# Scores of a linear-attention kernel: odd chunks on the neighbouring column tile and the other PSUM bank

## Chip, cores and metric

The kernel runs on all 8 cores of one Trainium2 chip. Each core works on two of the 16 sequences, and all cores hold the same weights. The metric is the device time in microseconds (us) of the slowest core. In the names below, PE is TensorE, DVE is VectorE, ACT is ScalarE, POOL is GpSimd and SP is SyncE; PEld is the weight load of TensorE.

## What is computed

Two layers follow each other, each on a layer-normed input and added back to it. The first is causal linear attention with 16 heads of 16 features, worked out in chunks; the second is a gated feed-forward layer.

```python
x = x + attn(layernorm(x));  x = x + ffn(layernorm(x))
# attn, per head
phi_q, phi_k = elu(q) + 1, elu(k) + 1
attn  = einsum('bnihk,bnjhk->bnhij', phi_q, phi_k) * tril   # the scores of one chunk
intra = einsum('bnhij,bnjhv->bnihv', attn, v)
inter = einsum('bnchk,bnhkv->bnchv', phi_q, prefix of sum(phi_k v))
y = (inter + intra) / clip(z_inter + z_intra, 1e-6)
out = y @ W_o.T
# ffn: sigmoid(xr @ W_r.T) * (relu(xk @ W_k.T)**2 @ W_v.T), xr and xk mix x with the token before
```

## The kernel before, in words

A core's 2048 tokens are worked on in 8 macros of 256 tokens. A macro m is two tiles (t = 0, 1) of 128 tokens, and a tile is 4 chunks (c) of 32 tokens. The number n = 2m + t counts tiles. The kernel writes out the order of each engine by hand; there is no scheduler. Semaphores tie the engines together, and each engine works through its list in order.

`scores(m, t)` makes the 32x32 score blocks of a tile. There is a matmul for each chunk c, each half of the features blk (2) and each slot (4 slots: two heads that share 32 partitions), so 32 of them in the program. Each contracts over 32 partitions (`rows`, the rows of its slot) and writes 32 partitions by 64 columns (two heads, told apart by the masked copies in `q_par`). Row tile and column tile of the array are both the slot's, so four tiles of the array, those on its diagonal, are in use. The plain fp32 matmuls show as two machine matmuls each, so the trace has 64 for one call. The scores of tile t go to bank t of the two in `bank_scores`.

`mask_scores(m, t)` (DVE, line 559) multiplies them with the causal mask into `probs`. `attend(m, t)` (PE, lines 876 and 888) multiplies `probs` with `v_pair` and `q_par` with `state`, and signals `pe_y`. `v_pair` holds the values laid out by slot: the 32 partitions of slot s hold the keys of the heads in slot s, zeros elsewhere. `values_for_pairs` (ACT, line 394) fills it with 16 copies per macro, each from the 32 partitions of a chunk to those of a slot. `ones_columns` (DVE, lines 505 and 507) sets once, in each of the two buffers, the columns of ones that give the denominator; ACT waits for `ONES` signals of it in the first two macros.

The order of the PE in the steady loop, for macro i, is: `queries(i)`, `attend(i-1, 0)`, `ffn_keys(i-2)`, `attend(i-1, 1)`, `keys(i)`, `values(i)`, `turn_y(i-1)`, `ffn_gate(i-2)`, `turn_keys(i)`, `project_out(i-1)`, `scores(i, 0)`, `state_products(i, 0)`, `turn_x(i+1)`, `ffn_values(i-2)`, `turn_x2(i-1)`, `scores(i, 1)`, `state_products(i, 1)`. Helpers hide the call, so by lines: 740 is a projection by feature (queries or keys), 749 one by token (values, or `project_out` where it writes `bank_y`), 757 `ffn_keys`, 764 `ffn_gate` or `ffn_values`, 826 and 832 `state_products`, 898 `turn_y`, 917 `turn_x2`.

ACT, from `turn_y`, does `round_y` (404), `values_for_state` (387), `keys_by_token` (372), `half_sigmoid` (436), `values_for_pairs` (394), `round_x` (356), `keep_x2T`. DVE, from `project_out`, does `residual1` (605), `statistics2`, `mask_scores(i, 0)`, `keep_state(i, 0)` (572), `normal2` (619), and then, from `round_x`, `rest_x` (542), `gate` (647), `time_shift` (626), `mix` (637), `mask_scores(i, 1)`, `keep_state(i, 1)`, `mix`, `normalise(i, 0)` (582 to 588). `attend(i, 1)` waits for the last of these, as its output takes the place of `attend(i, 0)` in `bank_y`. After the last macro there is a tail: `attend(7, 0)`, `attend(7, 1)`, `turn_y(7)`, `ffn_keys(6)` and the rest.

Of the kernel before, what the change touches and what calls it, by code (L numbers as in the profile page):

```python
# [28 lines left out]
P = 128  # L29
HEADS = 16  # L30
DH = 16
VW = DH + 1
PAIRS = HEADS // 2
CHUNK = 32
SLOTS = P // (2 * DH)
CHUNKS = P // CHUNK
TILES = 2
# [7 lines left out]
def build(nc, x, w_q, w_k, w_v, w_o, f_r, f_k, f_v, mu_r, mu_k, out):  # L45
    B, T, D = x.shape
    KB = D // P
# [8 lines left out]
    with ctx:  # L56
        def sb(name, shape, dt=F32):
            return ctx.enter_context(nc.sbuf_tensor(name, shape, dt))
# [7 lines left out]
        causal = sb("causal", [P, CHUNK])  # L66
# [31 lines left out]
        phi_k = sb("phi_k", [P, KB, MACRO])  # L98
        q_par = sb("q_par", [P, 2, KB, CHUNKS * TILES, 2, CHUNK])
# [3 lines left out]
        v_pair = sb("v_pair", [P, 2, CHUNKS, TILES, KB, 2, SLOTS, VW])  # L103

        k_par = sb("k_par", [P, 2, 2, TILES, D])
        probs = sb("probs", [P, TILES, CHUNKS, KB, 2, CHUNK])
        state = sb("state", [P, STATES, KB, CHUNKS, SLOTS * VW])
        den = sb("den", [P, TILES, HEADS])
        rden = sb("rden", [P, TILES, HEADS])
# [24 lines left out]
        bank_scores = ctx.enter_context(nc.psum_tensor("bank_scores", [P, 2, 512], F32))  # L134
# [28 lines left out]
        v_ones = sem("v_ones")  # L163
# [67 lines left out]
        out_ready = sem("out_ready")  # L231

        CONSTS = 4 + SLOTS
        ONES = CHUNKS + SLOTS
        COPIES = CHUNKS + CHUNKS * SLOTS

        def live(m):

# [99 lines left out]
        def _(act):  # L338
# [50 lines left out]
            def values_for_pairs(m, chunks):  # L389

                pairs = ps_v.rearrange("p t (b s r d) -> p (t b) s r d", s=SLOTS, r=2, d=DH)
                for c in chunks:
                    for slot in range(SLOTS):
                        a.activation(  # L394
                            v_pair[slot * CHUNK:(slot + 1) * CHUNK, m % 2, c].rearrange(
                                "p t b r s w -> p (t b) r s w")[:, :, :, slot, 0:DH],
                            pairs[c * CHUNK:(c + 1) * CHUNK, :, slot], ACT.Copy).then_inc(v_ready, 1)

# [72 lines left out]
        def _(dve):  # L471
            v = nc.vector
# [28 lines left out]
            def ones_columns(n):  # L501

                dve.wait_ge(v_zeroed, 3 * (n + 1))
                for c in range(CHUNKS):
                    v.memset(v_state[0:(c + 1) * CHUNK, n, :, c, :, DH:VW], 1.0).then_inc(v_ones, 1)
                for slot in range(SLOTS):
                    v.memset(v_pair[slot * CHUNK:(slot + 1) * CHUNK, n, :, :, :, :, slot, DH:VW]
                             .rearrange("p c t b r w -> p (c t b r) w"), 1.0).then_inc(v_ones, 1)

            def statistics(src, stats, signal):  # L510

# [41 lines left out]
            def mask_scores(m, t):  # L553

                n = TILES * m + t
                dve.wait_ge(pe_scores, n + 1)
                if n >= 2:
                    dve.wait_ge(pe_y, n - 1)
                v.tensor_tensor(probs[:, t].rearrange("p c b r q -> p (c b r) q"),
                                bank_scores[:, t].rearrange("p (g q) -> p g q", q=CHUNK),  # L560
                                causal[:, :].unsqueeze(1).to_broadcast([P, HEADS, CHUNK]),
                                ALU.mult).then_inc(probs_ready, 1)

            def keep_state(m, t):
# [151 lines left out]
        def _(pe):  # L716
# [121 lines left out]
            def scores(m, t):  # L838

                n = TILES * m + t  # L840
                if t == 0:
                    pe.wait_ge(phi_k_ready, m + 1)
                    pe.wait_ge(q_par_ready, m + 1)
                if n >= 2:
                    pe.wait_ge(probs_ready, n - 1)
                for c in range(CHUNKS):
                    for blk in range(KB):
                        for slot in range(SLOTS):
                            rows = slice(slot * CHUNK, (slot + 1) * CHUNK)
                            at = (c * KB + blk) * 2 * CHUNK  # L850
                            first = (t * CHUNKS + c) * CHUNK
                            last = mm(bank_scores[rows, t, at:at + 2 * CHUNK],  # L852
                                      phi_k[rows, blk, first:first + CHUNK],
                                      q_par[rows, m % 2, blk, t * CHUNKS + c].rearrange("p r q -> p (r q)"),
                                      start=True, stop=True)
                last.then_inc(pe_scores, 1)

            def attend(m, t):
# [11 lines left out]
                for half in range(2):  # L870
                    for blk in range(KB):
                        for low in range(2):
                            for par in range(2):
                                c, g = 2 * half + low, half * PAIRS + SLOTS * blk
                                rows = slice((2 * low + par) * CHUNK, (2 * low + par + 1) * CHUNK)
                                mm(ps_y[n][rows, g:g + SLOTS], probs[:, t, c, blk, par],
                                   v_pair[:, m % 2, c, t, blk, par],
                                   start=half == 0 and blk == 0, stop=False, skip_group_check=True)
                pe.wait_ge(state_ready, n + 1)
# [154 lines left out]
```

## Time and profile before

| what | value |
|---|---|
| time, median of 3 runs | 204.93 us (204.76 to 204.93) |
| the profiled execution's own time | 204.88 us |
| its span, slowest core (all cores) | 203.1 us (201.8 to 203.1) |
| PE busy | 177.2 us, 87% |
| DVE busy | 137.7 us, 68% |
| ACT busy | 104.6 us, 51% |
| POOL busy | 47.8 us, 24% |
| score matmuls (line 852) | 17.5 us, 1024 of them |

The span runs from the first to the last instruction of a core; the time of the execution is 1.8 us longer than the slowest span. A busy share is a mean over stages that have different limits, so it does not tell by itself what a faster piece of work is worth; for that one follows what each engine waits for. A macro in the steady part takes 20.3 us, by the distance of two like rows of the trace.

### The profile page before, as it was taken

To read this page: it belongs to the slowest core of one execution; us is meant where nothing else is said; L and a number is where in the kernel's file an instruction comes from. 1 tells how busy PE (TensorE), PEld (TensorE's weight loads), DVE (VectorE), ACT (ScalarE), POOL (GpSimd) and SP (SyncE) were. 2 spreads that over 40 slices of the span, in tenths; PEclk is the share of its full clock that TensorE was granted. 3 is DMA by queue.
4 is the path that set the end of the run, shared out by engine and by line. 5 is a ranking of instruction groups with operands and counts; after the bars stand their busy time and mean duration, and the time that the engine had idled before them with its cause. 6 is when DMAs were issued, how large, how long until landed. Compare 5 with 4: busy or idle time off the path is not lost. (4 is left out here: it accounts for less than half of the span.)

```text
span 203.1 us, 7411 instructions; the slowest of 8 cores (201.8 to 203.1 us)
## 1 busy us (share of the span) xinstructions
PE 177.2 (87%) x3224; PEld 155.1 (76%) x3224; DVE 137.7 (68%) x332; ACT 104.6 (51%) x272; POOL 47.8 (24%) x48
## 2 busy tenths in 40 slices
PE   0469667999999998999899989998999899778981
PEld 0269566898889887988797879887988797667861
DVE  4875873657793789478947894789578628744702
ACT  2224755269428942894289428942894289113130
POOL 2903900311050134013401340134113301201200
PEclk9999999999999999999999999999999999969999
DMA  5970000001000012001300130010000000100101
GB/s 140 203 225 0 0 5 3 3 2 58 3 0 3 3 40 70 2 3 37 73 0 5 36 74 0 3 36 24 0 3 33 25 0 6 55 3 0 52 0 52
DMA packets 6832, 6.50 MB, mean 32 GB/s; under 512 B 912, under 2 KB 6800, under 8 KB 6800
## 3 DMA queue, kind: packets, MB, share of 16 engines
q1 hardware_dynamic: 6800, 6.03, 10.9%
q8 instruction: 25, 0.41, 0.8%
q14 instruction: 7, 0.06, 0.1%
HBM read 3.93 MB, written 2.10 MB: 30 GB/s over the span
## 5 line engine op out<-in xcount | busy, mean ns | idle before, releaser
L394 ACT ACTIVATE v_pair<-bank 32x128 f32<-32x128 f32 x128 | 34.9, 273 | 2.9
L294 POOL TENSOR_TENSOR rstd<-ve,minus_half 128x2 f32<-128x2 f32 x16 | 11.1, 695 | 68.5 <-DVE ve L522 67.8
L301 POOL TENSOR_TENSOR q_par<-phi_q,par_mask 128x1024 f32<-128x1024 f32 x8 | 15.1, 1894 | 50.3 <-DVE phi_q L550 50.3
L605 DVE TENSOR_TENSOR x<-x_sb,bank_y 128x512 f32<-128x512 f32 x8 | 5.5, 688 | 18.5 <-PE bank_y L749 18.5
L852 PE MATMUL bank_scores<-q_par,phi_k 32*32 32x64 f32 x1024 | 17.5, 216 | 0.0
L757 PE MATMUL bank<-xk,f_t 128*128 128x256 f32 x64 | 16.9, 411 | 0.3 <-DVE xk L637 0.3
L740 PE MATMUL bank<-xT_hi,w_hi 128*128 128x256 f32 x64 | 15.3, 322 | 1.8 <-DVE xT_lo L542 1.8
L852 PEld LDWEIGHTS bank_scores<-q_par,phi_k 32*32 32x32 f32 x1024 | 14.9, 105 | 2.4 <-issue 1.2
L764 PE MATMUL bank<-f_t,act_k 128*128 128x256 f32 x64 | 15.4, 383 | 1.6 <-ACT tanh_r L436 1.6
L313 POOL TENSOR_TENSOR out_sb<-gated,x 128x512 f32<-128x512 f32 x7 | 10.9, 1557 | 23.5 <-DVE gated L647 23.5
L387 ACT ACTIVATE v_state<-bank 32x512 f32<-32x512 f32 (+3 forms) x32 | 16.1, 576 | 0.1
L536 DVE TENSOR_SCALAR xn<-x_sb,mv,rstd 128x256 f32<-128x256 f32 x16 | 14.5, 948 | 1.7 <-POOL rstd L294 1.7
L764 PE MATMUL bank<-f_t,xr 128*128 128x256 f32 x64 | 15.1, 379 | 0.0
L363 ACT ACTIVATE q_relu<-bank 128x512 f32<-128x512 f32 x8 | 4.8, 598 | 19.7 <-PE bank L740 19.7
L363 ACT ACTIVATE k_relu<-bank 128x512 f32<-128x512 f32 x8 | 4.8, 600 | 19.1 <-PE bank L740 19.1
L422 ACT ACTIVATE relu_k<-bank 128x512 f32<-128x512 f32 x8 | 4.8, 597 | 19.1 <-PE bank L757 19.1
L764 PEld LDWEIGHTS bank<-f_t,act_k 128*128 128x128 f32 x64 | 11.5, 190 | 3.8 <-issue 2.5
L757 PEld LDWEIGHTS bank<-xk,f_t 128*128 128x128 f32 x64 | 12.4, 204 | 2.5 <-DVE xk L637 0.5
L542 DVE TENSOR_TENSOR xT_lo<-bank,xT_hi 128x512 fp32r<-128x512 f32 x8 | 5.5, 692 | 12.7 <-ACT xT_hi L356 12.7
L740 PEld LDWEIGHTS bank<-xT_hi,w_hi 128*128 128x128 f32 x64 | 10.6, 205 | 4.3 <-issue 2.3
L740 PE MATMUL bank<-xT_lo,w_hi 128*128 128x256 f32 x64 | 13.6, 296 | 0.0
L740 PE MATMUL bank<-xT_hi,w_lo 128*128 128x256 f32 x64 | 13.5, 294 | 0.0
(120 smaller groups left out, 422.7 us busy)
## 6 DMA issues: line engine op xcount, KB each, us to landing
x_sb<-in_L_attn_x_dram SPq DMA_DIRECT2D x8, 256.0 KB, 4.8
out_dram<-out_sb SPq DMA_DIRECT2D x8, 256.0 KB, 2.5
w_nat<-in_L_attn_W_q_dram SPq DMA_DIRECT2D x1, 256.0 KB, 4.3
w_nat<-in_L_attn_W_k_dram SPq DMA_DIRECT2D x1, 256.0 KB, 5.7
w_nat<-in_L_attn_W_v_dram SPq DMA_DIRECT2D x1, 256.0 KB, 6.9
w_nat<-in_L_attn_W_o_dram SPq DMA_DIRECT2D x1, 256.0 KB, 8.0
w_nat<-in_L_ffn_W_r_dram SPq DMA_DIRECT2D x1, 256.0 KB, 8.3
w_nat<-in_L_ffn_W_k_dram SPq DMA_DIRECT2D x1, 256.0 KB, 8.5
```

Source lines behind the costliest of these rows:

```text
L294: g.tensor_tensor(out[:, :], ve[:, :], minus_half[:, :], ALU.pow).then_inc(signal, 1)
L301: g.tensor_tensor(q_par[:, m % 2].rearrange("p b g r q -> p (b g) r q"), phi_q[:, :, :].rearrange("p b (g q) -> p (b g) q", q=CHUNK).unsqu ...
L313: g.tensor_tensor(out_sb[:, m % 2], gated[:, :], x2[:, m % 2], ALU.add).then_inc(out_ready, 1)
L363: a.activation(relu[:, :], ps, ACT.Relu).then_inc(signal, 1)
L387: a.activation(v_state[rows, m % 2, :, c, :, 0:DH], heads[rows], ACT.Copy).then_inc(v_ready, 1)
L394: a.activation(v_pair[slot * CHUNK:(slot + 1) * CHUNK, m % 2, c].rearrange("p t b r s w -> p (t b) r s w")[:, :, :, slot, 0:DH], pairs[c * ...
L536: v.tensor_scalar(xn1[:, t], x_sb[:, m % 4, t], mv1[:, t, 0:1], rstd1[:, t:t + 1], ALU.subtract, ALU.mult).then_inc(xn1_ready, 1)
L542: v.tensor_tensor(xT_lo[:, :], ps_xT, xT_hi[:, :].bitcast(F32), ALU.subtract).then_inc(xT_lo_ready, 1)
L740: last = mm(ps[:, m], w[:, n, c, m * P:(m + 1) * P], o[:, c], start=j == 0, stop=j == len(parts) - 1)
L757: last = mm(ps[:, m], w[:, c, m * P:(m + 1) * P], x_t[:, c], start=c == 0, stop=c == KB - 1)
L764: last = mm(ps[:, t], x_t[:, c, t * P:(t + 1) * P], w[:, c], start=c == 0, stop=c == KB - 1)
L852: last = mm(bank_scores[rows, t, at:at + 2 * CHUNK], phi_k[rows, blk, first:first + CHUNK], q_par[rows, m % 2, blk, t * CHUNKS + c].rearra ...
```

## The change

The matmuls of a call are issued in another order: chunks c = 2·high and c = 2·high + 1 (`low` = 0, 1) alternate for each slot. The even chunk keeps the array tile (slot, slot). The odd one goes to the tile of the same rows and of the next columns, (slot, slot + 1), modulo 4. Even chunks write to bank 0 of `bank_scores`, odd ones to bank 1, and tile t uses half t of each bank. `probs` and `v_pair` follow this layout. `mask_scores` reads halves of two banks in one instruction. `ones_columns` needs two memsets per slot in place of one. As both tiles t now use both banks, `scores` waits for the mask of the tile before (n - 1), where it waited for that of tile n - 2.

```diff
-        probs = sb("probs", [P, TILES, CHUNKS, KB, 2, CHUNK])
+        probs = sb("probs", [P, TILES, 2, CHUNKS // 2, KB, 2, CHUNK])
-        ONES = CHUNKS + SLOTS
+        ONES = CHUNKS + 2 * SLOTS
+        def key_rows(slot, c):
+            at = (slot + c % 2) % SLOTS * CHUNK
+            return slice(at, at + CHUNK)
@@ values_for_pairs
-                            v_pair[slot * CHUNK:(slot + 1) * CHUNK, m % 2, c].rearrange(
+                            v_pair[key_rows(slot, c), m % 2, c].rearrange(
@@ ones_columns
                 for slot in range(SLOTS):
-                    v.memset(v_pair[slot * CHUNK:(slot + 1) * CHUNK, n, :, :, :, :, slot, DH:VW]
-                             .rearrange("p c t b r w -> p (c t b r) w"), 1.0).then_inc(v_ones, 1)
+                    for low in range(2):
+                        v.memset(v_pair[key_rows(slot, low), n, low::2, :, :, :, slot, DH:VW]
+                                 .rearrange("p c t b r w -> p c (t b r) w"), 1.0).then_inc(v_ones, 1)
@@ mask_scores
-                v.tensor_tensor(probs[:, t].rearrange("p c b r q -> p (c b r) q"),
-                                bank_scores[:, t].rearrange("p (g q) -> p g q", q=CHUNK),
-                                causal[:, :].unsqueeze(1).to_broadcast([P, HEADS, CHUNK]),
+                half = HEADS * CHUNK // 2
+                v.tensor_tensor(probs[:, t].rearrange("p l h b r q -> p l (h b r) q"),
+                                bank_scores[:, :, t * half:(t + 1) * half].rearrange("p l (g q) -> p l g q", q=CHUNK),
+                                causal[:, :].unsqueeze(1).unsqueeze(1).to_broadcast([P, 2, HEADS // 2, CHUNK]),
@@ scores
-                if n >= 2:
-                    pe.wait_ge(probs_ready, n - 1)
-                for c in range(CHUNKS):
+                if n >= 1:
+                    pe.wait_ge(probs_ready, n)
+                for high in range(CHUNKS // 2):
                     for blk in range(KB):
                         for slot in range(SLOTS):
-                            rows = slice(slot * CHUNK, (slot + 1) * CHUNK)
-                            at = (c * KB + blk) * 2 * CHUNK
-                            first = (t * CHUNKS + c) * CHUNK
-                            last = mm(bank_scores[rows, t, at:at + 2 * CHUNK],
+                            for low in range(2):
+                                c = 2 * high + low
+                                rows = slice(slot * CHUNK, (slot + 1) * CHUNK)
+                                at = ((t * 2 + high) * KB + blk) * 2 * CHUNK
+                                first = (t * CHUNKS + c) * CHUNK
+                                last = mm(bank_scores[key_rows(slot, c), low, at:at + 2 * CHUNK],
@@ attend
-                                mm(ps_y[n][rows, g:g + SLOTS], probs[:, t, c, blk, par],
+                                mm(ps_y[n][rows, g:g + SLOTS], probs[:, t, c % 2, c // 2, blk, par],
```

The list of PE, at `scores(0, 1)` in the first macro. Before:

```order
L852 MATMUL bank_scores<-q_par,phi_k 32x64 x32
L826 MATMUL bank_kv<-v_state,k_par 32x68 [waits state_ready]
L826 MATMUL bank_kv<-v_state,k_par 32x68 x15
L832 MATMUL bank_kv<-state,ident 32x136 x4
L740 MATMUL bank<-xT_hi,w_hi 128x256 [waits k_par_ready,xT_lo_ready]
```

And in the changed kernel, at the same place:

```order
L861 MATMUL bank_scores<-q_par,phi_k 32x64 [waits probs_ready]
L861 MATMUL bank_scores<-q_par,phi_k 32x64 x31
L833 MATMUL bank_kv<-v_state,k_par 32x68 [waits state_ready]
L833 MATMUL bank_kv<-v_state,k_par 32x68 x15
L839 MATMUL bank_kv<-state,ident 32x136 x4
```

The first of the 32 matmuls now waits for `probs_ready`, and their number is the same. Inside the group the rows read alike; their order goes from tiles (0,0), (1,1), (2,2), (3,3) to (0,0), (0,1), (1,1), (1,2), (2,2), (2,3), (3,3), (3,0).

The list of DVE, at the second `ones_columns`, ahead of the first `mask_scores`. Before:

```order
L492 TENSOR_TENSOR w_lo<-bank_scores,w_hi 128x512 [waits w_hi_ready]
L505 MEMSET v_state 32x2x16 [waits v_zeroed]
L505 MEMSET v_state 64x2x16
L505 MEMSET v_state 96x2x16
L505 MEMSET v_state 128x2x16
L507 MEMSET v_pair 32x32 x4
L559 TENSOR_TENSOR probs<-bank_scores,causal 128x512 [waits pe_scores]
```

And in the changed kernel:

```order
L497 TENSOR_TENSOR w_lo<-bank_scores,w_hi 128x512 [waits w_hi_ready]
L510 MEMSET v_state 32x2x16 [waits v_zeroed]
L510 MEMSET v_state 64x2x16
L510 MEMSET v_state 96x2x16
L510 MEMSET v_state 128x2x16
L513 MEMSET v_pair 32x2x8 x8
L566 TENSOR_TENSOR probs<-bank_scores,causal 128x512 [waits pe_scores]
```

Four memsets became eight of half the elements; nothing else moved in this list.

## Rows read from the trace of the kernel before

**Rows 1.** Page, part 1: busy us (share of the span) and instructions

```profile
PE 177.2 (87%) x3224; PEld 155.1 (76%) x3224; DVE 137.7 (68%) x332; ACT 104.6 (51%) x272; POOL 47.8 (24%) x48
```

**Rows 2.** Cores: span from first to last instruction, mean granted TensorE clock

```profile
core 0: 201.9 us, clock 0.992
...
core 3: 203.1 us, clock 0.991
...
core 6: 203.0 us, clock 0.983
```

**Rows 3.** Timeline cut to 107.06 to 107.09 us, PE: start, us, what, idle before

```profile
107.01 0.26 PE L852 MATMUL bank_scores<-q_par,phi_k 32*32 32x64 f32 x4
```

**Rows 4.** Timeline of a steady macro (i = 5), core 3

```profile
107.01 1.09 PE L852 MATMUL bank_scores<-q_par,phi_k 32*32 32x64 f32 x64
...
108.04 0.51 PEld L826 LDWEIGHTS bank_kv<-v_state,k_par 128*32 128x32 f32 x32
108.04 0.68 PE L826 MATMUL bank_kv<-v_state,k_par 128*32 128x68 f32 x32
...
110.23 0.73 DVE L619 TENSOR_SCALAR xn<-x,mv,rstd 128x256 f32<-128x256 f32 x2
111.02 0.42 PEld L917 LDWEIGHTS bank<-ident,xn 128*128 128x128 f32 x4 [0.38 <-DVE xn L619]
...
112.32 0.69 DVE L542 TENSOR_TENSOR xT_lo<-bank,xT_hi 128x512 fp32r<-128x512 f32 x1 [1.36 <-ACT xT_hi L356]
...
116.33 1.99 PE L757 MATMUL bank<-xk,f_t 128*128 128x256 f32 x8
...
118.46 0.42 DVE L588 TENSOR_TENSOR yn<-bank_y,rden 128x256 f32<-128x256 f32 x1
...
119.04 0.68 PE L876 MATMUL bank_y<-v_pair,probs 128*32 128x68 f32 x32 [0.71 <-DVE yn L588]
```

**Rows 5.** Busy time by stretch, same macro: PE, PEld, DVE, ACT, POOL, clock

```profile
103.53:112.30 8.77, 8.77 (x184) 7.49 (x186) 4.43 (x12) 8.38 (x26) 0.69 (x1) 1.00 0.01 3
...
112.32:118.88 6.56, 6.00 (x132) 4.84 (x120) 6.45 (x13) 2.16 (x5) 1.67 (x1) 1.00 0.30 79
```

**Rows 6.** Timeline of the second macro's end and the third's start

```profile
51.90 0.69 DVE L542 TENSOR_TENSOR xT_lo<-bank,xT_hi 128x512 fp32r<-128x512 f32 x1 [1.17 <-ACT xT_hi L356]
...
53.25 0.50 PE L740 MATMUL bank<-xT_hi,w_hi 128*128 128x256 f32 x2
...
56.72 0.42 DVE L588 TENSOR_TENSOR yn<-bank_y,rden 128x256 f32<-128x256 f32 x1
...
58.03 0.68 PE L876 MATMUL bank_y<-v_pair,probs 128*32 128x68 f32 x32
...
62.21 0.60 PE L898 MATMUL bank<-ident,yn 128*128 128x128 f32 x4
```

**Rows 7.** Timeline of the start, DVE

```profile
17.75 0.69 DVE L550 SCALAR_TENSOR_TENSOR phi_q<-q_exp,q_relu 128x512 f32<-128x512 f32 x1 [1.80 <-ACT q_exp L364]
...
27.67 0.59 DVE L507 MEMSET v_pair<- 32x32 f32 x4
...
33.56 0.69 DVE L542 TENSOR_TENSOR xT_lo<-bank,xT_hi 128x512 fp32r<-128x512 f32 x1 [3.52 <-ACT xT_hi L356]
```

**Rows 8.** Timeline of the tail, PE, core 3

```profile
174.39 0.66 PE L876 MATMUL bank_y<-v_pair,probs 128*32 128x68 f32 x32
...
176.83 0.68 PE L876 MATMUL bank_kv<-v_pair,probs 128*32 128x68 f32 x32 [1.16 <-DVE state L572]
...
179.16 1.11 PE L898 MATMUL bank<-ident,yn 128*128 128x128 f32 x4 [1.03 <-DVE yn L588]
180.06 2.98 PE L757 MATMUL bank<-xk,f_t 128*128 128x256 f32 x8
```

**Rows 9.** Busy time by stretch, core 6; the number after POOL is the granted clock

```profile
25.00:33.00 8.00, 5.94 (x110) 5.26 (x111) 4.55 (x14) 4.45 (x17) 0.94 (x2) 0.57 0.01 3
```

**Rows 10.** The same for core 3, in its tail

```profile
178.85:182.30 3.45, 3.14 (x10) 2.70 (x11) 1.73 (x4) 0.60 (x1) 0.00 (x0) 0.51 0.00 0
```

More of the change, by code:

```diff
@@ L843, in scores @@
                     pe.wait_ge(q_par_ready, m + 1)
-                if n >= 2:
-                    pe.wait_ge(probs_ready, n - 1)
-                for c in range(CHUNKS):
+                if n >= 1:
+                    pe.wait_ge(probs_ready, n)
+                for high in range(CHUNKS // 2):
                     for blk in range(KB):
                         for slot in range(SLOTS):
-                            rows = slice(slot * CHUNK, (slot + 1) * CHUNK)
-                            at = (c * KB + blk) * 2 * CHUNK
-                            first = (t * CHUNKS + c) * CHUNK
-                            last = mm(bank_scores[rows, t, at:at + 2 * CHUNK],
-                                      phi_k[rows, blk, first:first + CHUNK],
-                                      q_par[rows, m % 2, blk, t * CHUNKS + c].rearrange("p r q -> p (r q)"),
-                                      start=True, stop=True)
+                            for low in range(2):
[4 more added lines that the diff above has]
+                                last = mm(bank_scores[key_rows(slot, c), low, at:at + 2 * CHUNK],
+                                          phi_k[rows, blk, first:first + CHUNK],
+                                          q_par[rows, m % 2, blk, t * CHUNKS + c].rearrange("p r q -> p (r q)"),
+                                          start=True, stop=True)
                 last.then_inc(pe_scores, 1)
```

## The prediction

> **What bounds the kernel now.** I read the page first, then the spans of the cores, then the timeline of one steady macro, and then the places where that pattern does not hold: start, third macro, tail.
>
> The page has PE busy for 177.2 us of 203.1 [rows 1], and the change is to matmuls, so at first sight every microsecond of scores looks like a microsecond of time. The timeline says otherwise. In a steady macro PE waits twice, and each wait stands behind scores. `turn_x2` starts at 111.02 because `normal2` on DVE ends at 110.96 (110.23 + 0.73). The second `attend` starts at 119.04, after PE stood idle for 0.71 us, because the last `yn` of `normalise` ends at 118.88 [rows 4].
>
> Is that DVE chain itself waiting for scores? It starts at 112.32 with `xT_lo`, which waited 1.36 us for ACT [rows 4]. From there to 118.88 DVE is busy for 6.45 of 6.56 us, so neither `mask_scores(i, 1)` nor anything else in it waits for PE. ACT, before it, is busy for 8.38 of 8.77 us from 103.53 to 112.30, from `round_y` on, which waits for `turn_y` [rows 5]. So the macro goes round in this circle: `turn_y` on PE, ACT's copies, DVE's list up to `yn`, and then PE's `attend(i, 1)`, keys and values up to the next `turn_y`. No score matmul lies on it. The same rows stand in macros 3 to 7.
>
> **What the change does to the scores.** The first four machine matmuls of a call are all in flight after 0.26 us [rows 3], each taking up to 0.24, so they start about 7 ns apart. All 64 take 1.09 us [rows 4]: (1.09 - 0.26) / 15 groups of four = 55 ns per group. Four start at once and then all wait until their tiles are free. With eight tiles in use, eight matmuls need about 8 x 7 = 56 ns to be issued, which just fits in the 55 ns of a round. I get 7 further rounds of 55 ns + 7 x 7 + 0.24 = 0.67 us, a saving of 0.42 us per call. The bounds: 0 (1.09 as before) if two tiles that share their rows or their columns can't run together; 0.55 (half of 1.09) if the fixed part shrinks as well. For columns that differ over the same rows the trace has a like: the 32 state matmuls take 0.68 us, or 0.51 for their loads [rows 4], at (0.68 - 0.26) / 7 = 60 ns per group of four. They share all 128 rows and have different moving data and weights, and they run four abreast. For two row tiles that share columns, writing to two banks, the trace has nothing. I take 0.42, as the nearest row is near.
>
> A rule speaks against the gain. The Trainium skill, "TensorE: Matmul & The Clock Gate", section "The mechanism", says that a weight load overlaps a matmul in flight only when their row groups differ; here each even and odd pair shares its row group. By that rule the loads of a pair would follow each other and the calls would stay near 1.09 us, so the kernel's time would not move (the third case below). The state matmuls do not bear it out: their loads share all row groups and 32 of them fit in 0.51 us, while each matmul is in flight for over 0.2.
>
> **What 16 x 0.42 = 6.7 us become.** I go through the calls.
> - `scores(i, 0)`, macros 1 to 7: PE comes 0.42 earlier to `turn_x2`, which waits for DVE's `normal2`. That chain starts at the end of `project_out`, ahead of the scores. Worth 0; PE idles longer there.
> - `scores(i, 1)`, macros 2 to 6: `queries` start earlier, and the wait before the second `attend` grows from 0.71 to about 1.1 us, for the same `yn`. Worth 0.
> - Macro 0: PE waits for `xT_lo` at 33.56, which waited 3.52 us for ACT [rows 7]. Both calls are worth 0.
> - Macro 1's second call is the exception. From it PE goes on without a wait through `queries` (53.25) and the second `attend` (58.03) to `turn_y` at 62.21 [rows 6]. The cover: `xT_lo` is ready at 52.59, 0.66 before `queries`; `yn` at 57.14, 0.89 before the `attend`. Both slacks are over 0.42, so `turn_y` comes 0.42 earlier, and so does all that follows from it. Worth -0.42, once.
> - Macro 7: the second `attend` at 176.83 waited 1.16 us for DVE's `state` [rows 8], whose chain does not wait for scores. Worth 0 to the path, but the idle ahead of it grows to about 1.6 us, as `attend(7, 0)` does start earlier.
>
> **The other parts.** The new wait of PE for the mask of tile n - 1 costs nothing: behind it on PE stand all the macro's matmuls, but `mask_scores(i, 0)` comes ahead of `normal2` on DVE, for which PE has already waited in `turn_x2`, and `mask_scores(i, 1)` comes ahead of the `yn` for which `attend(i, 1)` has waited. If that cover were gone, PE would wait for one mask. In macro 0 DVE has 3.52 us of idle time behind mask and state [rows 7]. The eight memsets cost 4 x 0.15 = 0.6 us more twice (0.59 for four, at the most the same for each smaller one). The first four fall into the 1.80 us in which DVE waits for ACT, the second into the 3.52 [rows 7]. The mask reads two banks in one instruction; the trace has no such read. It costs from 0 to the price of one short DVE instruction more, 0.15 as above, and of the two per macro the second is in the circle: 0 to 6 x 0.15 = 0.9 us. I take 0, as elements and output stay the same. ACT's 16 copies go to the same four groups of partitions in another order: 0. `attend` reads blocks of the same shape: 0.
>
> So the path is 0.42 shorter: 203.1 - 0.42 = 202.7, and with the 1.8 us by which the profiled execution's time (204.88, against the median of 204.93) exceeds its span, 204.5.
>
> **The clock takes it back.** Time is that of the slowest core, and the cores differ by what clock they were granted. Core 0 ends at 201.9. Core 6 ends at 203.0 [rows 2], with a clock of 0.57 from 25 to 33 [rows 9]: 1.2 GHz for most of that stretch. Cores 1 and 5 are like it. Core 3 kept the full 2.4 GHz there but fell to 0.51 from 178.85 on [rows 10], after idling 1.16 us, a burst of `attend`, and 1.03 us more [rows 8]. That cost `turn_y` 1.11 against 0.60 [rows 6, 8] and `ffn_keys` 2.98 against 1.99 [rows 4, 8]: 1.5 us. The other seven had the same idle stretches and kept their clock, so the tail stands on an edge. The change lengthens the first of these to 1.6 us, and a core that lost time early may lose it there as well: 203.0 - 0.42 + 1.1 to 1.5 = 203.7 to 204.1, or 205.5 to 205.9. I take 205.6.
>
> **The cases.**
> 1. Forecast, 45%: eight tiles run, and the clock falls in the tail on a core that was slow at the start too. 205.6; its own range 204.9 to 206.0. For it: core 3. Against it: only one core in eight fell.
> 2. 30%: as above without more falls: 204.5 (204.3 to 204.8). This is the case on the other side, faster by 0.2%. It decides when no core has both falls: 0.42 gained stands against 1.1 or more.
> 3. 15%: pairs of tiles do not run together, because the loads over the same rows or the writes from the same columns take turns: 204.9. (The skill's rule above ends here too.) Were the calls slower than now, PE's 0.71 of slack before the second `attend` would absorb it up to that point, and beyond it each 0.1 us would cost 0.6 in six macros.
> 4. 5%: the mask over two banks costs up to 0.15 us more per call: 204.5 + 0.9 = 205.4, without the clock.
> 5. 5%: more than one macro gains, because a slack that I read as DVE's is PE's in some cores: 2 x 0.42 or more, 204.1 or less.
>
> **The numbers.** About 0.2% (0.4 us) is what a measurement of this kernel can tell from no change, so faster is under 204.5, slower over 205.3. Case 1 gives slower 0.35, same 0.10. Case 2 gives faster 0.17, same 0.13. Case 3 same 0.13, slower 0.02; case 4 slower 0.03, same 0.02; case 5 faster 0.05. Sum: faster 0.22, same 0.38, slower 0.40. The range 204.3 to 206.0 leaves out the faster part of cases 2 and 5 and two falls at full cost.
>
> **What would show it.** The groups of line 861 take 0.67 us in place of 1.09. The wait before the second `attend` grows to 1.1 us in steady macros, that before `turn_x2` by 0.4, and macros still take 20.3 us. `turn_y` of macro 1 comes 0.4 us earlier. In the tail, the wait before `attend(7, 1)` is 1.6 us, and more than one core shows half the clock behind it, with spans near 204. Groups at 1.09 would point to case 3, a mask over 0.69 us to case 4. I am wrong in the main point if macros get shorter than 20.3 us, or if all cores keep their clock in the tail.

## The result: 0.2% slower, and where that comes from

| | median | runs |
|---|---|---|
| before | 204.8 us (204.36 to 205.4) | 20 |
| changed | 205.29 us (204.42 to 205.98) | 20 |

The ratio is 1.0023, with a 95% interval of 1.0013 to 1.0033: 0.5 us slower. Here and below the medians are over all runs, while ratios and counts of mean clocks leave out the five runs that were in the chip's slower state, so that a ratio need not be the quotient of two medians. The profiled execution took 205.57 us. The line numbers have moved: scores are now 861, the mask 566, state 579, `xT_lo` 548, `yn` 595, `attend` 885, `turn_y` 907, `turn_x2` 926, `ffn_keys` 764, projections by feature 747.

The page, part 1, against [rows 1], and the spans of the cores against [rows 2]:

```profile
PE 177.3 (87%) x3224; PEld 153.7 (75%) x3224; DVE 137.6 (67%) x340; ACT 104.6 (51%) x272; POOL 48.0 (24%) x48
```

```profile
core 0: 203.2 us, clock 0.974
...
core 3: 203.8 us, clock 0.975
core 4: 202.6 us, clock 0.982
```

PE on the slowest core (core 3 in both profiles) is busy as long as before although every score call got shorter. The clocks say why: before, no core had a mean below 0.98; now five of eight have 0.973 to 0.975.

The timeline of a steady macro on core 3, against [rows 4]. It begins with `scores(4, 0)`, so counted from 0 it is macro 4 in both kernels, and not 5 as the heading of those rows has it:

```profile
107.62 0.85 PE L861 MATMUL bank_scores<-q_par,phi_k 32*32 32x64 f32 x64
...
110.84 0.73 DVE L626 TENSOR_SCALAR xn<-x,mv,rstd 128x256 f32<-128x256 f32 x2
111.62 0.42 PEld L926 LDWEIGHTS bank<-ident,xn 128*128 128x128 f32 x4 [0.62 <-DVE xn L626]
...
112.94 0.69 DVE L548 TENSOR_TENSOR xT_lo<-bank,xT_hi 128x512 fp32r<-128x512 f32 x1 [1.37 <-ACT xT_hi L361]
...
119.08 0.42 DVE L595 TENSOR_TENSOR yn<-bank_y,rden 128x256 f32<-128x256 f32 x1
...
119.65 0.68 PE L885 MATMUL bank_y<-v_pair,probs 128*32 128x68 f32 x32 [0.95 <-DVE yn L595]
```

A call takes 0.85 us where it took 1.09. The wait ahead of `turn_x2` went from 0.38 to 0.62, the one ahead of the second `attend` from 0.71 to 0.95: both by 0.24, just what the call lost. The distance from one `xT_lo` to the next is 20.33 us in macros 3 to 7 of both kernels. In the steady part the gain turns into idle time of PE, all of it.

Macro 1 to 2, the exception, against [rows 6]:

```profile
52.75 0.69 DVE L548 TENSOR_TENSOR xT_lo<-bank,xT_hi 128x512 fp32r<-128x512 f32 x1 [1.19 <-ACT xT_hi L361]
...
53.83 0.50 PE L747 MATMUL bank<-xT_hi,w_hi 128*128 128x256 f32 x2
...
58.60 0.68 PE L885 MATMUL bank_y<-v_pair,probs 128*32 128x68 f32 x32
```

From `xT_lo` to the `queries` behind the score call is 1.08 us; before it was 1.35. From there on all comes earlier: the step from this `xT_lo` to the next is 19.48 us in place of 19.74 on every core, 0.26 less.

The tail, against [rows 8], and its granted clock, against [rows 10] (in the last view the columns are busy us of PE, PEld, DVE, ACT and POOL, then the clock):

```profile
174.75 0.66 PE L885 MATMUL bank_y<-v_pair,probs 128*32 128x68 f32 x32
...
177.38 0.68 PE L885 MATMUL bank_kv<-v_pair,probs 128*32 128x68 f32 x32 [1.35 <-DVE state L579]
...
179.71 1.00 PE L907 MATMUL bank<-ident,yn 128*128 128x128 f32 x4 [1.02 <-DVE yn L595]
...
180.50 3.27 PE L764 MATMUL bank<-xk,f_t 128*128 128x256 f32 x8
```

```profile
173.00:179.00 6.00, 4.33 (x203) 3.62 (x201) 4.31 (x11) 0.97 (x3) 1.27 (x1) 1.00 0.14 46
179.00:184.00 5.00, 4.29 (x16) 3.70 (x17) 2.10 (x5) 0.79 (x2) 0.00 (x0) 0.66 0.01 3
```

The idle ahead of `attend(7, 1)` grew from 1.16 to 1.35 us, and behind it the clock falls to 1.2 GHz, as it did on core 3 before. In these two profiled executions that was one core of eight before, and now it is all eight. From the last `xT_lo` to the end a core takes 48.6 us where the clock holds and 50.0 to 50.5 where it falls, in both kernels. So a fall in the tail costs 1.4 to 1.9 us, 1.6 in the mean.

One execution is little for a thing that differs from core to core, and the mean clocks of the timed runs say more. In the traces of the two kernels a core has a mean clock of 0.976 or less only where it has a long slow stretch at the start and falls in the tail as well, so I take such a mean as the sign of both. Of the changed kernel's 20 runs 17 have such a core (42 of 160 cores). The kernel before has none in 20 runs on a chip with the same median for it (204.81 us), but one in 17 of 23 runs on a second chip and in 13 of 24 on a third. On the third, where both kernels were timed, it is 31 of 88 cores with the change and 34 of 192 without. So the changed kernel shows more of these falls, and the kernel before is not free of them.

The mask over two banks (per instruction, ns min/median/max) and the second group of memsets, against [rows 7]:

```profile
L566 DVE TENSOR_TENSOR probs<-bank_scores,causal x16: 677/689/692, 29.2 to 175.9; 128x512 f32<-128x512 f32 x16
```

```profile
27.66 0.72 DVE L513 MEMSET v_pair<- 32x16 f32 x8
29.21 0.69 DVE L566 TENSOR_TENSOR probs<-bank_scores,causal 128x512 f32<-128x512 f32 x1 [0.83 <-PE bank_scores L861]
```

Before, the mask took 677/690/693 ns: the second bank costs nothing. Eight memsets take 0.72 us against 0.59 for four, and DVE idles after them.

**Where I had not looked: the start of a core with a slow clock.** On most cores the clock is at 1.2 GHz for a part of the time from 25 to 33 us, on some for nearly all of it [rows 9]. There a score call cost more, and gives back more. Two such cores, before (core 6) and after (core 3), in the first macro:

```profile
28.10 1.93 PE L852 MATMUL bank_scores<-q_par,phi_k 32*32 32x64 f32 x64
...
33.85 1.10 PE L852 MATMUL bank_scores<-q_par,phi_k 32*32 32x64 f32 x64
34.13 0.69 DVE L542 TENSOR_TENSOR xT_lo<-bank,xT_hi 128x512 fp32r<-128x512 f32 x1 [2.24 <-ACT xT_hi L356]
...
35.73 0.50 PE L740 MATMUL bank<-xT_hi,w_hi 128*128 128x256 f32 x2
```

```profile
27.99 1.18 PE L861 MATMUL bank_scores<-q_par,phi_k 32*32 32x64 f32 x64
...
33.50 0.85 PE L861 MATMUL bank_scores<-q_par,phi_k 32*32 32x64 f32 x64
34.02 0.69 DVE L548 TENSOR_TENSOR xT_lo<-bank,xT_hi 128x512 fp32r<-128x512 f32 x1 [3.00 <-ACT xT_hi L361]
...
35.13 0.51 PE L747 MATMUL bank<-xT_hi,w_hi 128*128 128x256 f32 x2
```

The first call went from 1.93 to 1.18 us, -0.75. Before, `queries` started 1.60 us after `xT_lo` did, 0.91 later than its 0.69 us required: PE was late, and both score calls were on the path. Now `queries` come 1.11 us after `xT_lo`, 0.49 sooner. That is less than the 0.75 + 0.25 that the two calls lost: from the start of the first call to that of the second it is 5.51 us in place of 5.75, only 0.24 less. The slow stretch ends where it ends, and of the matmuls between the calls more now fall into it (the last groups of line 747 take 0.63, 0.63, 0.55 and 0.40 us, those of line 740 took 0.42, 0.40, 0.40 and 0.40). The next step is 18.73 us on this core, against 19.20; over all cores with the long slow stretch it is 18.4 to 18.8 (five) against 19.0 to 19.4 (three). So on just the cores that set the time, the change gained in macro 0 too.

### The profile page after: what moved, and what is told of

Its sections match the earlier page's. It is cut to its first block and busy times, and to the rows that moved or that the text cites. A ratio compares the mean times of both kernels' runs of the same rounds, so it can differ in the third digit from the quotient of the medians.

```text
span 203.8 us, 7419 instructions; the slowest of 8 cores (202.6 to 203.8 us)
## 1 busy us (share of the span) xinstructions
PE 177.3 (87%) x3224; PEld 153.7 (75%) x3224; DVE 137.6 (67%) x340; ACT 104.6 (51%) x272; POOL 48.0 (24%) x48
## 5 line engine op out<-in xcount | busy, mean ns | idle before, releaser
L612 DVE TENSOR_TENSOR x<-x_sb,bank_y 128x512 f32<-128x512 f32 x8 | 5.5, 687 | 18.8 <-PE bank_y L756 18.8
L318 POOL TENSOR_TENSOR out_sb<-gated,x 128x512 f32<-128x512 f32 x7 | 10.9, 1559 | 23.4 <-DVE gated L654 23.4
L368 ACT ACTIVATE k_relu<-bank 128x512 f32<-128x512 f32 x8 | 4.8, 599 | 20.7 <-PE bank L747 20.7
L885 PE MATMUL bank_y<-v_pair,probs 128*32 128x68 f32 x480 | 10.2, 225 | 4.7 <-DVE yn L595 4.7
L368 ACT ACTIVATE q_relu<-bank 128x512 f32<-128x512 f32 x8 | 4.8, 599 | 18.4 <-PE bank L747 18.4
L861 PE MATMUL bank_scores<-q_par,phi_k 32*32 32x64 f32 x1024 | 14.0, 228 | 0.0
L885 PEld LDWEIGHTS bank_y<-v_pair,probs 128*32 128x32 f32 x480 | 7.9, 109 | 8.0 <-issue 6.9
```

What stands on the lines that cost most here:

```text
L318: g.tensor_tensor(out_sb[:, m % 2], gated[:, :], x2[:, m % 2], ALU.add).then_inc(out_ready, 1)
L368: a.activation(relu[:, :], ps, ACT.Relu).then_inc(signal, 1)
L861: last = mm(bank_scores[key_rows(slot, c), low, at:at + 2 * CHUNK], phi_k[rows, blk, first:first + CHUNK], q_par[rows, m % 2, blk, t * CHU ...
L885: mm(ps_y[n][rows, g:g + SLOTS], probs[:, t, c % 2, c // 2, blk, par], v_pair[:, m % 2, c, t, blk, par], start=half == 0 and blk == 0, sto ...
```

## Experiments

The theory: the calls are shorter and the path is too, by 0.26 us everywhere and more on slow cores, and the clock fall in the tail takes it back. The rivals: the clock of the slow cores is set at the start and the tail is beside the point; or the calls don't get shorter by having more tiles in use, but by the order of the list.

**The changed kernel once more**, on another chip (the third of those above). 

> The changed kernel once more, beside the next three on one chip, since the time of before differs by 1 us between chips. Main theory: 1.001 to 1.004 of before, with more cores below full clock in the tail than before shows. Rival: under 1.000, if the loss was that of one chip.

Measured: 205.42 us (12 runs) against 205.08 (24 runs), ratio 1.0007 (0.9986 to 1.0029). Four of eight cores fell in the tail in the profile. Which cores fall is not fixed, nor how many; the medians of the changed kernel differ by 0.13 us between the chips.

**Chunk by chunk.** Tiles and banks as in the changed kernel, but the two chunks of a pair follow each other in the list.

```diff
-                    for blk in range(KB):
-                        for slot in range(SLOTS):
-                            for low in range(2):
+                    for low in range(2):
+                        for blk in range(KB):
+                            for slot in range(SLOTS):
```

> The changed kernel with its two banks and eight array tiles, but the chunks issued one after the other instead of alternately, so that eight matmuls over four tiles precede the eight over the other four. Theory A (each array tile takes its matmuls from the list on its own, whatever stands between them): a call still takes about 0.85 us, the waits before the second attend stay near 0.95 us, and the time is that of the changed kernel, 205.3. Theory B (matmuls start strictly in the order of the list, so only alternating chunks run side by side): a call goes back to about 1.09 us, the wait to 0.71, and the time to that of before, 204.8.

```profile
111.16 0.94 PE L861 MATMUL bank_scores<-q_par,phi_k 32*32 32x64 f32 x64
...
118.59 0.68 PE L885 MATMUL bank_y<-v_pair,probs 128*32 128x68 f32 x32 [0.89 <-DVE yn L595]
```

Measured: 205.67 us (12 runs) against 205.85 on that chip, ratio 1.0009 (0.9986 to 1.0032), which tells nothing between the two theories (their 205.3 and 204.8 us are times of the first chip). The call does, and it lies between them, nearer the first: it takes 0.94 us, 0.09 more than alternately and 0.15 less than with four tiles. So most of the gain comes from the second set of tiles, whose chunk begins while the one ahead of it still runs (its first matmul starts 53 ns into the call), and a smaller part from alternating. The step of macro 1 was 19.58, -0.15: again the call's own saving.

**Slot by slot, in the kernel before.** How far does that independence of the list go, and how much slack is there?

```diff
-                for c in range(CHUNKS):
+                for slot in range(SLOTS):
                     for blk in range(KB):
-                        for slot in range(SLOTS):
+                        for c in range(CHUNKS):
```

> The kernel before, with the 32 score matmuls of a call issued slot by slot (slot is the outermost loop), so that eight program matmuls in a row go to the same tile of the array. Nothing is added, left out or moved elsewhere. Theory A (an array tile takes its matmuls as soon as it is free, however they are listed): the call stays near 1.1 us and a steady macro at 20.33 us. Theory B (that holds only within what has been handed to PE already, some 33 pairs of load and matmul by the trace of the changed kernel): the first half of a call holds only two of the four slots, two tiles work at a time, and the call takes about twice as long, 1.8 to 2.2 us. That would test the slack too. Extra time E per call, met by two waits of 0.38 us (turn_x2) and 0.71 us (second attend): PE is late by 2E - 0.38 - 0.71 at the second attend, so with E = 0.8 a macro becomes about 0.5 us longer, 20.8 us, in five or six macros, and the kernel some 3 us slower (207 to 208.5). If a steady macro grew already with E below 0.5, my reading of the two waits as slack would be wrong.

Core 0, a steady macro (i = 3, one ahead of that of [rows 4]):

```profile
102.37 3.18 PE L852 MATMUL bank_scores<-q_par,phi_k 32*32 32x64 f32 x64
105.58 0.69 DVE L559 TENSOR_TENSOR probs<-bank_scores,causal 128x512 f32<-128x512 f32 x1 [1.14 <-PE bank_scores L852]
107.74 0.68 DVE L542 TENSOR_TENSOR xT_lo<-bank,xT_hi 128x512 fp32r<-128x512 f32 x1
109.07 3.17 PE L852 MATMUL bank_scores<-q_par,phi_k 32*32 32x64 f32 x64
...
117.79 0.68 PE L876 MATMUL bank_y<-v_pair,probs 128*32 128x68 f32 x32
```

Measured: 242.67 us (2 runs), ratio 1.1847 (1.1825 to 1.187). Both theories missed the call: it takes 3.17 us, three times as long, with the same instructions. By the individual starts 13 matmuls of the first slot go one by one, 56 ns apart, before the first of the next slot starts; then the two slots alternate for three rounds, and the next 10 are alone again. A slot has 16 machine matmuls, so the next slot starts when three of this one are left: PE looks only a few instructions past one that has to wait for its tile. The slack came out as counted: with 2.08 us more per call the sum says 20.33 + 2 x 2.08 - 0.38 - 0.71 = 23.4 us for a macro, and most cores have 23.6 to 23.7. Both waits of PE are gone, and now DVE's mask waits for PE (1.14). Most of the rest of the 38 us stands at the two ends: the first call takes 4.7 to 5.8 us, as it falls into the slow stretch of the start, and from the last `xT_lo` to the end it is 54.5 to 56.4 us.

**Half the columns.** The changed kernel with each score matmul moving 32 columns in place of 64; half of the scores are not computed.

```diff
-                                last = mm(bank_scores[key_rows(slot, c), low, at:at + 2 * CHUNK],
+                                last = mm(bank_scores[key_rows(slot, c), low, at:at + CHUNK],
-                                          q_par[rows, m % 2, blk, t * CHUNKS + c].rearrange("p r q -> p (r q)"),
+                                          q_par[rows, m % 2, blk, t * CHUNKS + c, 0],
```

> The changed kernel with each score matmul cut to 32 of its 64 columns (the second head of each pair gets no scores), the same number of instructions. Theory A (a call of the changed kernel is bound by the array tiles, 55 ns for each matmul of a tile): the 8 rounds take 28 ns each or the 7 ns per start, and the call falls from 0.85 to about 0.65 us. Theory B (beyond the first 33 or so of the 64 matmuls the call is bound by how fast TensorE is handed instructions, some 8 ns for a load and its matmul): the second half does not get faster, and the call stays over 0.75 us.

```profile
111.56 0.75 PE L861 MATMUL bank_scores<-q_par,phi_k 32*32 32x32 f32 x64
```

Measured: one run, 204.89 us. The call takes 0.75 us, so half the work saves only 0.10 us of 0.85. Here are the individual starts in a call of the changed kernel, in ns from the first one; with half the columns the second line has nearly the same pace (from 270 to 562 ns):

```
matmuls 1 to 33:  0 6 13 20 26 33 40 46  80 86 93 ... 182  191 198 ... 238  265
from the 34th on: 321 329 346 362 379 396 406 412 423 429 440 446 457 462 473 ... 590 606 623 640
```

The first 33 come in rounds of eight per 55 ns, as forecast. Then there is a gap of 56 ns, and the other 31 come at about 10 ns each. So the second half isn't limited by tiles or by columns. The break stands at the same place when the chunks come one after the other. The calls with 96 matmuls below say the same: (1.17 - 0.85) / 32 = 10 ns each. At that point PE seems to be handed pairs of load and matmul at 10 ns each; what sets that pace was not isolated. The Trainium skill, "TensorE: Matmul & The Clock Gate", section "The mechanism", gives PE a reorder window that is 64 deep. The 33 pairs ahead of the gap are 66 instructions, which is near that size. But a store that is filled again at 10 ns a pair while it empties would not run dry there, as 26 pairs more would have come in the first 265 ns. And the rounds of the first part end with the same matmul, whether the 33rd starts at 238 ns (half the columns), at 265, or at 429 (the call at 1.2 GHz shown above). So the count is what the traces show, and why it is 33 stays open.

**One longer call at the end.** The last call does its first half twice, 16 program matmuls more with the same result, so that PE idles less ahead of `attend(7, 1)`.

```diff
-                for high in range(CHUNKS // 2):
+                again = (0,) if n == TILES * MACROS - 1 else ()
+                for high in again + tuple(range(CHUNKS // 2)):
```

> The changed kernel with the very last call of scores made longer: it issues the first half of its matmuls twice (16 more in the program, the same values written again), about 0.25 us. Main theory (the gain of macro 1 is real, and the loss comes from TensorE's clock in the tail, where the idle time before attend(7, 1) grew): with attend(7, 0) back at its old place fewer cores fall in the tail, and the time is 204.5 to 204.7, under before and under the changed kernel. Rival (the loss comes from the steady macros or from the start: memsets, the mask over two banks, the new wait): one padded call out of 16 changes nothing, 205.3.

Measured: 205.94 us (12 runs) against 205.85, ratio 1.0018 (0.9998 to 1.0038). The expected gain was missed. The idle ahead of `attend(7, 1)` came down from 1.35 to 1.04 us, less than the 1.15 of the kernel before, and four of eight cores still fell; the 1.0 us of idle behind it stayed. Some 0.4 us of this time lies outside the spans as well: it exceeds the slowest span by 2.15 us in the median, where that is 1.7 to 1.8 in the two kernels compared.

So the length of that one idle stretch does not decide. Over the profiled executions without a fill it was 1.04 us with four cores fallen (this run), 1.15 with one (before), 1.26 with five (chunk by chunk), 1.35 with eight and with four (the changed kernel twice), 1.46 with three (half the columns) and 1.47 with two (the next run).

**The same in all calls but the last.** (`n <` in place of `n ==` above.)

> The changed kernel with all calls of scores padded in the same way by 16 repeated matmuls, except the very last, so that only the tail keeps the faster call. Main theory (the tail alone makes the loss): the gain of macro 1 is gone and more cores fall in the tail than before, 205.4 to 205.6, no faster than the changed kernel. Rival (the shorter calls in the steady macros make the loss, by idle time or contention there): the time goes back to before, 204.8.

Measured: 207.4 us (6 runs), ratio 1.0081 (1.0055 to 1.0107). Both theories missed. The calls take 1.17 us, the wait ahead of the second `attend` is 0.64 to 0.68, as the longer calls have it, and yet one macro took 20.7 to 21.3 us on every core. In it PE stood still while no semaphore was due, here on core 2:

```profile
95.36 0.39 PE L839 MATMUL bank_kv<-state,ident 128*32 128x136 f32 x2 [1.15 <-issue]
```

The program is longer by 240 program matmuls (480 machine matmuls), and the queue that loads instructions moved 29 packets in place of 25. On all eight cores PE stops at this same line, for 0.6 to 1.2 us, and goes on 1.3 to 1.6 us after a 16 KB packet of that queue has ended; the two kernels compared have none like it (over 0.15 us) from 36 to 180 us. That fits instructions that came late, though no run varied it. Only two of eight cores fell in the tail, but with macros of another length before it this run does not test the tail.

**Fill the idle of the tail.** Matmuls whose output nobody reads, placed in the two idle stretches. First on the changed kernel:

```diff
             attend(LAST, 0)
+            pe.wait_ge(gated_ready, LAST - 1)
+            fill(ps_k, 8)
             attend(LAST, 1)
+            fill(ps_k, 6)
             turn_y(LAST)
```

> The changed kernel with TensorE kept at work in its two idle stretches of the tail: 8 matmuls whose result nobody reads before attend(7, 1) and 6 before turn_y(7). Main theory (the clock in the tail is the loss): no core shows half the clock from 178 to 183 us, turn_y(7) takes 0.6 us and the ffn_keys behind it 2.0, and the time is 204.3 to 204.6, which is the gain of macro 1 and a little of what before loses on single cores. Rival (the loss is elsewhere): 205.3 or more, as the added matmuls delay attend(7, 1).

Measured: 203.7 us (6 runs), ratio 0.991 (0.9888 to 0.9932). In the profile no core fell, and from the last `xT_lo` to the end all took 48.6 to 48.8 us. Then on the kernel before:

> The kernel before, with the same 8 and 6 matmuls that fill TensorE's idle stretches of the tail. Main theory (the tail's clock costs before as well, on fewer cores, and the changed scores are worth only the 0.26 us of macro 1): 0.992 to 0.994 of before, 0.26 us over the changed kernel with the fill. Rival (most of what the filled changed kernel gained is the scores' own gain, which the clock had hidden): 0.997 or more.

Measured: 204.58 us (12 runs), ratio 0.9977 (0.9958 to 0.9996). The two ratios are from different chips, on which the kernel before had medians of 205.85 and 205.08, so I ran both again on one chip:

> The changed kernel with the idle of TensorE in the tail filled by matmuls whose output nobody reads (8 before the state product that the second attend waits for, 6 ahead of turn_y), run beside the same edit of the kernel before on one chip. With the clock held in the tail, what is left between the two kernels should be the one path saving, 0.26 us in macro 1: 0.1% faster than the kernel before with the same filling. If instead it is 0.7% faster, as the two filled kernels on different chips suggested (0.991 and 0.9977 of the kernel before), the change gives something on the path that I have not found; if it is the same or slower, the shorter path is lost elsewhere.

> The kernel before with the same filling of the tail. Theory A (the clock fall in the tail is what the slowest core pays, 1.6 us, in the changed kernel always and in the kernel before in part of its runs): no core falls in the tail, time 0.2 to 1% below the kernel before, and 0.26 us above the filled changed kernel. Theory B (the early falls set the slowest core and the tail is beside the point): within 0.2% of the kernel before.

| filled kernel, same chip | median | ratio to before (204.81) |
|---|---|---|
| changed | 203.67 us (5 runs) | 0.9936 (0.9922 to 0.995) |
| before | 204.63 us (11 runs) | 0.9994 (0.9984 to 1.0005) |

Here is core 0 of the filled changed kernel at the place of [rows 8 and 10]. Idle is 0.21 us where it was 1.35 in the changed kernel, `ffn_keys` take 1.89 us in place of 3.27, and the clock stays at 1.00:

```profile
177.14 0.68 PE L890 MATMUL bank_kv<-v_pair,probs 128*32 128x68 f32 x32 [0.21 <-DVE state L579]
...
179.96 1.89 PE L764 MATMUL bank<-xk,f_t 128*128 128x256 f32 x8
```

```profile
179.00:184.00 5.00, 4.89 (x32) 4.34 (x32) 2.56 (x5) 1.83 (x3) 0.00 (x0) 1.00 0.00 0
```

None of the 34 timed runs of the filled kernels on these three chips has a core at a mean clock of 0.976 or less. With the clock held the changed kernel is 0.96 us faster than the one before, not the 0.26 that I had expected. The rest is the start: on the cores with the long slow stretch there, the step behind macro 0 is 18.4 to 18.7 us in the changed one (cores 0, 2, 4) and 19.3 in the other (cores 0, 4, 5). Their mean spans over the timed runs (mean clock 0.98) are 201.93 and 202.83 us. The starts of core 0, filled before and filled changed, show what rows of the unfilled kernels showed above:

```profile
27.71 1.93 PE L857 MATMUL bank_scores<-q_par,phi_k 32*32 32x64 f32 x64
...
33.73 0.69 DVE L542 TENSOR_TENSOR xT_lo<-bank,xT_hi 128x512 fp32r<-128x512 f32 x1 [2.24 <-ACT xT_hi L356]
...
35.39 0.51 PE L740 MATMUL bank<-xT_hi,w_hi 128*128 128x256 f32 x2
```

```profile
28.09 1.18 PE L866 MATMUL bank_scores<-q_par,phi_k 32*32 32x64 f32 x64
...
34.12 0.69 DVE L548 TENSOR_TENSOR xT_lo<-bank,xT_hi 128x512 fp32r<-128x512 f32 x1 [2.99 <-ACT xT_hi L361]
...
34.90 0.50 PE L747 MATMUL bank<-xT_hi,w_hi 128*128 128x256 f32 x2
```

`queries` follow `xT_lo` by 1.66 us and by 0.78. That the rest is the start is read from these rows; the kernel before with its start filled, which would test it, was not run.

This splits the 0.5 us. Filling saves the changed kernel 205.29 - 203.67 = 1.6 us, the price of one tail fall, and the kernel before 204.81 - 204.63 = 0.2. The path gains 0.96. The net, 1.6 - 0.2 - 0.96 = 0.5 us, has to come out as the measured one, as it is the same four medians subtracted in another order; what it shows is the size of the parts. One of the four is from another set of runs: the changed kernel without the fill was not timed on this chip, but the kernel before has 204.80 and 204.81 us in the two sets.

**Fill the start as well.** One more warming block (`keep_warm`) ahead of the first `turn_keys`, beside the filled tail:

> The changed kernel with the fill of the tail, and one more round of 12 unread matmuls in the 3.4 us at the start in which TensorE waits for phi_k(0). Main theory (the cores differ by the clock they lost in 25 to 33 us and in the tail, and by nothing else): the clock is full from 25 to 33 on most cores, the spans of the cores come within 0.6 us of each other, and the time is 0.986 to 0.990 of before. Rival (the early loss is hidden behind ScalarE's copies, which end the wait for xT_lo(1)): no more than the filled tail alone, 0.991.

Measured: 203.48 us (7 runs), ratio 0.9925 (0.9897 to 0.9952); in the profile the clock held up to the last few us on six of eight cores, and cores 3 and 4 still fell at 27 us. It was forecast at 0.986 to 0.990, and is no better than the filled tail alone, as its rival had it. And with eight matmuls more at the start:

> The changed kernel with the tail filled and with more unread matmuls at the start, ahead of turn_keys(0): the warming block a second time and eight more. With the tail filled and one warming block added, cores 3 and 4 still fell to half the clock at 27 us. Theory A (early falls cost little once the tail is held): the same time as with the tail alone filled, within 0.2%. Theory B (they cost up to 1 us on the slowest core): 0.2 to 0.5% faster than with the tail alone filled, all cores at a mean clock of 0.99 or more.

Measured: 204.94 us (11 runs), ratio 1.001 (0.9997 to 1.0023). In the profile no core fell ahead of the last few us, all have a mean clock of 0.996 or more, and the slowest span is 202.1 us in the median of the runs. Yet the time exceeds the slowest span by 2.8 us in the median, where it is 1.7 to 1.8 in the kernel before, the changed one and both with the filled tail alone. (Two other variants show some of it: 1.7 to 3.0 us with one longer call, 1.7 to 2.5 with tail and start filled by one block.) So 1 us was lost outside the spans; what it is stays open. By the time, neither theory came true. By the spans the first is right: the slowest is 202.1 us against 202.0 with the tail alone filled, so with the tail held, the early stretch is worth little to the changed kernel. The best versions are the changed kernel with the tail filled, or with tail and start filled by one block: 203.5 to 203.7 us, 0.6 to 0.9% below the kernel before on their chips.

## Why the prediction came out

The forecast was 205.6 us, and 205.29 was measured. The two forces are the forecast ones, a shorter path and a clock fall in the tail that outweighs it, but both terms were mis-sized, the gain by 0.3 us and the loss by 0.4, and that they cancel is luck. By the prediction's steps:

- **The call, 1.09 to 0.67: wrong in size.** It is 0.85, -0.24 in place of -0.42. The rounds of eight per 55 ns are there, but only for the first 33 matmuls; I took a pace seen over four and over 32 state matmuls for one that would hold over 64 in less time. Neither of those rows has a 34th matmul at that pace.
- **Pairs of tiles that share rows: right.** They run together, as the state matmuls had said. By the rule of "TensorE: Matmul & The Clock Gate" (the Trainium skill, section "The mechanism") that loads overlap matmuls only in other row groups, the call would have stayed at 1.09; the trace, with 0.85, does not agree.
- **Steady macros worth 0: right.** 20.33 us before and after, the two waits longer by 0.24 each (forecast 0.42 and 0.4). The slot-by-slot kernel tested these slacks from the other side, within 0.3 us.
- **Macro 1 gains once: right in place**, -0.26 for the forecast -0.42, since it is the call's own saving.
- **"Macro 0: both calls are worth 0": wrong on slow cores.** It was read from core 3, which kept its clock there. On cores at 1.2 GHz from 25 to 33 us the calls are on the path. They give about 0.5 us between the two profiles, and 0.7 in the filled pair (0.96 - 0.26). I had cited core 6 for its clock and not looked at its waits.
- **New wait, mask, memsets, ACT's copies at 0: right.** No wait for `probs_ready` appears ahead of scores; the mask is at 689 ns.
- **The clock in the tail: right in place, too small, and its reason not shown.** It is eight cores in the profile (four in another) and 1.6 us, where I had at least one core and 1.1 to 1.5. The idle ahead of it is 1.35 us, not 1.6. I had the longer idle bring the fall; that the idle stretches of the tail bring it is shown by filling them, but with 1.04 us four cores fell and with 1.15 one. Why the changed kernel falls more often stays open.

With the measured terms the sum on the slowest core is 203.0 - 0.26 - 0.5 + 1.6 = 203.8, which is the span of the profile (the 0.5 and the 1.6 are read from that same profile, so this checks the account and not a forecast). The forecast 203.8 had a gain of 0.42 for 0.76 and a loss of 1.2 for 1.6. Of the cases, 1 came true. Case 2, without the clock, would have been not 204.5 but 203.7, as the filled kernel shows: had the clock held, my number for it would have been 0.8 us too high.

## What to carry over

Before a shorter piece of work is priced, look for where it is on the path on the core that sets the time, at the clock that this core has there; a core with a full clock shows other waits. When work leaves an engine whose idle stretches sit near a clock fall, the price of the fall (here 1.6 us) is to be set against the gain (here 0.96), and idle time that can't be avoided may be filled with matmuls that nobody reads. How often a core falls is to be read from the mean clocks of many runs, as one kernel showed eight fallen cores in one execution and four in another. Tiles of the array only help if the list alternates among them within a few instructions: the same 64 matmuls took 0.85, 0.94, 1.09 or 3.17 us by tiles and order.

## What I had not expected of the hardware

- The order in the list: four tiles, slots outermost, 3.17 us; slots innermost, 1.09 us.
- Of a call's 64 small matmuls the first 32 start within 238 ns with 64 columns and within 163 ns with 32. Behind the 33rd the pace is 10 ns in both.
- At 1.2 GHz a call with four tiles took 1.93 us, 1.8 times its 1.09; one with eight tiles took 1.18, only 1.4 times its 0.85. In that call rounds of eight start every 108 ns, 13.5 ns for each matmul, and its last 31 come at 13.9 ns. So its second half is hardly slower than its first, and the call gets 39% shorter (at 2.4 GHz 22%).
- A DVE read over two PSUM banks costs the same as over one, 689 against 690 ns.
- A fill at the start that held the clock on every core came with 1 us more outside the spans, which is more than it gave.
- A program with 480 machine matmuls more stops at one place on all eight cores for 0.6 to 1.2 us, shortly behind a 16 KB packet of the queue that loads instructions.
